# Attention blocks: direct transfers of the split parts, maxima's rows issued by SyncE, and a mask by matmul for the second group of heads

### What is the reference?

```python
h = x @ W1 + b1
h = jnp.swapaxes(h.reshape(B, S, H, 3 * d), 1, 2)
q, k, v = (h[..., :d], h[..., d:2 * d], h[..., 2 * d:])
w = jnp.einsum('bhqd,bhkd->bhqk', q, k) / dk
mask = jnp.tril(jnp.ones((S, S), dtype=x.dtype))
w = jax.nn.softmax(w * mask - (1.0 - mask) * NEG_BIG, axis=-1)
a = jnp.einsum('bhqk,bhkd->bhqd', w, v)
a = jnp.swapaxes(a, 1, 2).reshape(B, S, E)
return a @ Wp + bp
```

### Which lines change?

Buffers QP and KP become one, QK, with q and k side by side. The three parts go from QB straight to the six row blocks of QK by six transfers within SBUF, each issued once its parts are made, the first behind hi, three behind mid and two behind lo; the buffer in DRAM is gone. The maxima's rows are issued by SyncE instead of ScalarE, from a tile of 8x256 instead of 16x128, which takes two transposes instead of one, and in even slots they are made ahead of the low part of the next image's input. For the second group of heads S2 is preset with the mask by three matmuls, and GpSimd's two selections for that group are left out. The raw weights w1 move to another buffer.

```diff
-    bounce = nc.dram_tensor("bounce", [RING, 2, 3, P, S], BF16).ap()
...
-        mB = sb("mB", [TT * HU, 2, 2, P], BF16)
+        mB = sb("mB", [HU, 2, 2, S], BF16)
...
-        QP = sb("QP", [P, RING, HU, S], BF16)
-        KP = sb("KP", [P, RING, HU, S], BF16)
+        QK = sb("QK", [P, RING, HU, 2, S], BF16)
+        QP, KP = QK[:, :, :, 0, :], QK[:, :, :, 1, :]
...
-        w1_sb = QP[:, :, :, :].rearrange("p r h t -> p (r h t)")[:, 0:2 * CH * 3 * E].bitcast(F32).rearrange(
-            "p (c o e) -> p c o e", c=CH, o=3)
...
+        PARTS = QB[:, :, :, :, :].rearrange("p b o s t -> p b (o s) t")
...
+        w1_sb = PT[:, 1, :].rearrange("p (c o e) -> p c o e", c=CH, o=3)
...
+        def parts_sent(eng, u, k, lap):
+
+            if unit_ok(u + 2):
+                need(eng, s_qp[(k + 2) % RING], (lap + (k + 2) // RING + 1) * 96)
...
                     need(pool, s_lo, w - 1)
                     pool.tensor_tensor(QR[:, odd, :, :], QF[:, odd, :, :], QB[:, odd, :, 0, :],
                                        ALU.subtract).then_inc(s_r1, 1)
-                if unit_ok(u):
-                    select(u, 1)
                 if unit_ok(w):
                     need(pool, s_mid, w + 1)
                     pool.tensor_tensor(QB[:, odd, :, 2, :], QR[:, odd, :, :], QB[:, odd, :, 1, :],
...
                     need_sp(s_ac, u - 2)
                     for c, dst in ((0, AU), (1, SC)):
                         sp.dma_start(dst[:, b, :], OS[c:P:2, b, :, :]).then_inc(s_oc[b], 16)
-                if unit_ok(w):
-
-
-                    r = (k + 3) % RING
-                    need_sp(s_scr, (w + 1) * 16)
-                    need_sp(s_p2, (w - 3) * 2)
-                    for o, dst, plan in ((0, QP, ((0, 0, 3, 3), (3, 0, 2, 2), (5, 0, 1, 1))),
-                                         (1, KP, ((0, 0, 1, 3), (3, 1, 1, 2), (5, 2, 1, 1)))):
-                        for at, part0, parts, count in plan:
-                            src = bounce[r, o, part0:part0 + parts].rearrange("s (d h) t -> (s d) (h t)", h=HU)
-                            if parts < count:
-                                src = bounce[r, o, part0:part0 + 1].rearrange(
-                                    "s (d h) t -> s d (h t)", h=HU).to_broadcast([count, D, HU * S])
-                            sp.dma_start(dst[at * D:(at + count) * D, r, :, :], src).then_inc(s_qp[r], 16)
+                if unit_ok(u + 1):
+
+                    need_sp(s_ms, u + 2)
+                    for s in range(2):
+                        sp.dma_start(QP[KQ + s:KQ + s + 1, (k + 1) % RING, :, :],
+                                     mB[:, (k + 1) % 2, s, :]).then_inc(s_mrow, 16)
                 w = u + 4
                 if unit_ok(w):
 
-                    need_sp(s_lo, w + 1)
-                    need_sp(s_qp[k % RING], (lap + (k + 4) // RING) * 96)
-                    sp.dma_start(bounce[k % RING].rearrange("o s p t -> p (o s) t"),
-                                 QB[:, k % 2, :, :, :].rearrange("p o s t -> p (o s) t")).then_inc(s_scr, 16)
+                    send(u, k, s_hi, (w - 3) * 2, ((0, 0, 0),))
+                    send(u, k, s_mid, 0, ((1, 1, 0), (2, 0, 1), (3, 1, 1)))
+                    send(u, k, s_lo, 0, ((4, 2, 0), (5, 0, 2)))
+
+            def send(u, k, made, scored, blocks):
+
+                need_sp(made, u + 5)
+                need_sp(s_p2, scored)
+                for at, q, kk in blocks:
+                    sp.dma_start(QK[at * D:(at + 1) * D, k % RING, :, :, :],
+                                 PARTS[:, k % 2, q:4 + kk:3 + kk - q, :]).then_inc(s_qp[k % RING], 16)
...
-                if unit_ok(u + 1):
-
-                    need_act(s_ms, u + 2)
-                    for s in range(2):
-                        act.dma_start(QP[KQ + s:KQ + s + 1, (k + 1) % RING, :, :].rearrange(
-                            "p h (t q) -> p (h t) q", t=TT), mB[:, (k + 1) % 2, s, :]).then_inc(s_mrow, 16)
                 if unit_ok(u):
                     exponential(u, 1)
                 if unit_ok(w):
 
                     need(act, s_r1, w + 1)
-                    need(act, s_scr, (w - 1) * 16)
+                    parts_sent(act, u, k, lap)
                     nc.scalar.copy(QB[:, odd, :, 1, :], QR[:, odd, :, :]).then_inc(s_mid, 1)
...
                 elif not odd and image_ok(n + 2):
                     low_part(u, n, k)
-                if unit_ok(u + 1):
-
-                    b = (k + 1) % 2
-                    need(dve, s_mt, u + 2)
-                    need(dve, s_mrow, u * 32)
-                    dve.tensor_scalar(mB[:, b, 0, :], S1[0:TT * HU, 1024:1024 + P], -1.0, None, ALU.mult)
-                    dve.drain()
-                    dve.scalar_tensor_tensor(out=mB[:, b, 1, :], in0=S1[0:TT * HU, 1024:1024 + P], scalar=-1.0,
-                                             in1=mB[:, b, 0, :], op0=ALU.mult, op1=ALU.subtract).then_inc(s_ms, 1)
+                if unit_ok(u + 1) and (not unit_ok(u - 2) or odd):
+                    max_rows(u, k)
                 if unit_ok(v):
                     row_max(v, k + 2, 0)
                 if unit_ok(w):
 
                     need(dve, s_qa, (w + 1) * 2)
-                    need(dve, s_scr, (w - 1) * 16)
+                    parts_sent(dve, u, k, lap)
...
 
+            def max_rows(u, k):
+
+                b = (k + 1) % 2
+                need(dve, s_mt, u + 2)
+                need(dve, s_mrow, u * 32)
+                dve.tensor_scalar(mB[:, b, 0, :], S1[0:HU, 1024:1024 + S], -1.0, None, ALU.mult)
+                dve.drain()
+                dve.scalar_tensor_tensor(out=mB[:, b, 1, :], in0=S1[0:HU, 1024:1024 + S], scalar=-1.0,
+                                         in1=mB[:, b, 0, :], op0=ALU.mult, op1=ALU.subtract).then_inc(s_ms, 1)
+
             def normalise(u, n, k):
 
                 need(dve, s_oc[k % 2], n * 32)
                 dve.reciprocal(SC[:, k % 2, :], SC[:, k % 2, :])
                 dve.drain()
+                if k % 2 == 0 and unit_ok(u + 1):
+                    max_rows(u, k)
                 if k % 2 == 0 and image_ok(n + 2):
                     low_part(u, n, k)
...
-                m = mx[:, b, :].rearrange("p (h t) -> p h t", t=TT)[:, GH * g:GH * (g + 1), :]
-                dve.tensor_reduce(m[:, :, 1],
+                m = mx[:, b, :].rearrange("p (t h) -> p t h", t=TT)[:, :, GH * g:GH * (g + 1)]
+                dve.tensor_reduce(m[:, 1, :],
                                   S1[:, 0:1024].rearrange("p (h q) -> p h q", h=GH), AX, ALU.max).then_inc(s_mx, 1)
-                dve.tensor_reduce(m[:, :, 0],
+                dve.tensor_reduce(m[:, 0, :],
                                   S1[:, 1024:1536].rearrange("p (h q) -> p h q", h=GH), AX, ALU.max).then_inc(s_mx, 1)
...
                 if g == 0:
                     need(pe, s_mrow, (u + 1) * 32)
                 need(pe, s_exp, u * 2 + g)
+                if g == 1:
+                    for hh in range(0, GH, 2):
+                        dst = S2[:, hh * S:(hh + 2) * S].rearrange("p (h q) -> p h q", h=2)[:, :, 0:P]
+                        mm(dst, maskb[:, :], identb[:, :].rearrange("p (o q) -> p o q", o=1).to_broadcast([P, 2, P]),
+                           start=True, stop=False, skip_group_check=True)
+                    mm(S2[:, 1024:1536].rearrange("p (h q) -> p h q", h=GH), maskb[:, :],
+                       identb[:, :].rearrange("p (o q) -> p o q", o=1).to_broadcast([P, GH, P]),
+                       start=True, stop=False, skip_group_check=True)
                 for j in range(GH):
                     h = GH * g + j
                     mm(S2[:, j * S:(j + 1) * S], KP[0:KM, k % RING, h, 0:P], QP[0:KM, k % RING, h, :],
-                       start=True, stop=True)
+                       start=(g == 0), stop=True, skip_group_check=True)
                 for j in range(GH):
                     h = GH * g + j
                     ins = mm(S2[:, 1024 + j * P:1024 + (j + 1) * P], KP[0:KM, k % RING, h, P:S],
-                             QP[0:KM, k % RING, h, P:S], start=True, stop=True)
+                             QP[0:KM, k % RING, h, P:S], start=(g == 0), stop=True, skip_group_check=True)
                 ins.then_inc(s_p2, 1)
 
             def weighted(u, n, k, g):
...
                 if g == 0:
                     need(pe, s_os, u)
                     need(pe, s_va, n + 1)
-                need(pe, s_sel, u * 4 + 2 * (g + 1))
+                if g == 0:
+                    need(pe, s_sel, u * 2 + 2)
+                else:
+                    need(pe, s_exp, u * 2 + 2)
                 vb = Va[:, (k // 2) % 2, :, :, :, :]
                 for kt in range(TT):
                     for j in range(GH):
...
                 if unit_ok(u + 1):
 
                     need(pe, s_mx, (u + 2) * 4)
-                    pe.transpose(S1[0:TT * HU, 1024:1024 + P], mx[:, (k + 1) % 2, :], ident[:, :]).then_inc(s_mt, 1)
+                    for tt in range(TT):
```

(5 more changed lines are left out.)

### What does the profiler show before the change?

One profiled execution on the slowest core, in us unless ns is written; L12 is line 12 of the kernel. 1 busy time (PEld: TensorE's weight loads), 2 busy tenths in 40 slices (PEclk: granted clock), 3 DMA queues, 4 the chain that ended last, 5 costly groups with the idle time before them and its releaser, 6 DMA issues.

```text
span 659.1 us, 13476 instructions
## 1 busy us (share of the span) xinstructions
PE 524.2 (80%) x4458; PEld 427.7 (65%) x4458; DVE 412.7 (63%) x746; ACT 311.4 (47%) x496; POOL 313.4 (48%) x431
## 2 busy tenths in 40 slices
PE   2957788688798888878887988687639788999996
PEld 2755677466576666666665656465428678888886
DVE  6584556556667776777677766755525645666554
ACT  1200232534545545544455554244356656778872
POOL 8200322635446454646454654441245545766661
PEclk9987999988989999999899988797858989999999
DMA  8300032333444435443444444433402433444421
GB/s 260 122 0 1 21 109 87 112 115 112 133 121 126 133 114 150 124 138 109 144 114 136 128 131 143 115 94 98 155 17 70 156 100 129 142 153 136 154 83 48
DMA packets 61507, 74.72 MB, mean 113 GB/s; under 512 B 8176, under 2 KB 50848, under 8 KB 61472
## 3 DMA queue, kind: packets, MB, share of 16 engines
q1 hardware_dynamic: 58576, 73.82, 35.8%
q10 hardware_dynamic: 2896, 0.46, 0.4%
HBM read 48.81 MB, written 16.78 MB: 100 GB/s over the span
## 4 chain that ended last, share of the span: by engine, by line
PE 33%; DMA 17%; ACT 13%; DVE 10%; issue 9%; POOL 6%; DVEq 4%; SPq 4%; ACTq 3%; POOLq 0%
DMA KP<-bounce 10%; DMA bounce<-QB 4%; SPq L581 4%; ACT PT L744 3%; DMA QP<-mB 3%; PE PM L1188 2%; ACT S L801 2%; PE PO L1215 2%; PE PO L1293 2%; DVEq L1023 2%; PE PM L1190 2%; PE PM L1189 2%; PE S L1188 2%; POOL QB L450 2%; PE S L1229 2%
## 5 line engine op out<-in xcount | busy, mean ns | idle before, releaser
L477 POOL TENSOR_SCALAR_AFFINE_SELECT PT<-PT 128x512 f32<-128x512 f32 x128 | 78.8, 640 | 111.2 <-ACT PT L744 111.2
L1052 DVE TENSOR_REDUCE mx<-S 128x4 f32<-128x1024 f32 x64 | 78.3, 1224 | 72.2 <-PE S L1259 72.2
L744 ACT ACTIVATE PT<-S 128x1536 f32<-128x1536 f32 x64 | 92.6, 1448 | 34.7 <-PE S L1274 15.0
L444 POOL TENSOR_TENSOR QR<-QF,QB 128x512 f32<-128x512 f32 x32 | 37.4, 1170 | 99.6 <-DVE QB L1000 99.6
L1293 PE MATMUL PO<-PT,Va 128*32 128x256 f32 (+1 forms) x1024 | 57.5, 344 | 11.5 <-POOL PT L477 11.1
L1270 PE MATMUL S<-QP,KP 98*128 98x256 bf16 x256 | 41.6, 288 | 29.2 <-DMA QP<-mB 18.5
L699 ACT ACTIVATE QF<-PM,bqk_sb 128x256 f32<-128x256 f32 x64 | 26.9, 471 | 77.6 <-PE PM L1190 77.4
L492 POOL TENSOR_TENSOR wL<-farena,wH 128x1024 fp32r<-128x1024 f32 x16 | 35.2, 2201 | 45.6 <-ACT wH L764 45.6
L1022 DVE RECIPROCAL SC<-SC 128x256 f32<-128x256 f32 x32 | 55.8, 1744 | 0.1
L1115 DVE TENSOR_TENSOR gL<-S,gH 128x512 fp32r<-128x512 f32 x32 | 22.0, 691 | 50.0 <-ACT gH L805 50.0
L722 ACT COPY OS<-PO 128x512 f32<-128x512 f32 x32 | 18.8, 586 | 71.8 <-PE PO L1293 71.8
(11 more groups left out here) (194 smaller groups left out, 1570.8 us busy)
## 6 DMA issues: line engine op xcount, KB each, us to landing
bounce<-QB SPq DMA_DIRECT2D x32, 384.0 KB, 3.2
farena<-in_wx SPq DMA_DIRECT2D x16, 515.0 KB, 3.7
farena<-in_wx SPq DMA_DIRECT2D x16, 512.0 KB, 3.7
QP<-bounce SPq DMA_DIRECT2D x32, 192.0 KB
KP<-bounce SPq DMA_DIRECT2D x32, 192.0 KB
hN<-in_x SPq DMA_DIRECT2D x8, 512.0 KB, 8.9
QP<-bounce SPq DMA_DIRECT2D x32, 128.0 KB
KP<-bounce SPq DMA_DIRECT2D x32, 128.0 KB
```

The lines of the kernel that those rows point to most:

```text
L444: pool.tensor_tensor(QR[:, odd, :, :], QF[:, odd, :, :], QB[:, odd, :, 0, :], ALU.subtract).then_inc(s_r1, 1)
L477: pool.affine_select(out=v, in_=v, compare_op=ALU.is_ge, fill=0.0, base=0, pattern=[[0, GH], [1, P]], channel_multiplier=-1).then_inc(s_se ...
L744: nc.scalar.activation(PT[:, g, :], S2[:, :], ACT.Exp, scale=float(D) ** -0.5).then_inc(s_exp, 1)
L1052: dve.tensor_reduce(m[:, :, 1], S1[:, 0:1024].rearrange("p (h q) -> p h q", h=GH), AX, ALU.max).then_inc(s_mx, 1)
```

### What were the times without the change?

| | |
|---|---|
| median of 3 runs | 663.69 us (662.96 to 664.98) |
| profiled execution | 660.84 us, span 659.1 us |
| PE busy (matmuls) | 524.2 us, 80% of the span |
| DVE busy | 412.7 us, 63% |
| ACT busy | 311.4 us, 47% |
| POOL busy | 313.4 us, 48% |
| DMA share of the chain that ended last | 17% |
| moved by DMA | 74.72 MB, mean 113 GB/s |
| mean granted TensorE clock | 0.93 of full speed |

### Faster or slower?

The edit saved 3.2% of the run time.

The changed kernel takes 641.62 us (median of 4 runs, 639.21 to 644.79) against 663.33 us before (4 runs): a ratio of 0.9679, 95% interval 0.9633 to 0.9724, so 21.7 us or 3.2% faster. The profiled execution took 641.66 us.

A forecast was written before the change was run, and what follows sets the result against it. The prediction took the attention to be bound by a loop through TensorE and VectorE, broken into by transfers. Its sum, 37 - 17.6 - 6, about 13 us less, gave 650 us, between 633 and 667 us.

The forecast's parts named there:

- 37 us for waits that end: TensorE in the attention: 18.6 us for DRAM blocks, most of 16.6 for rows, half of 7.9 for selections would go.
- 17.6 us for the masks: Mask matmuls on TensorE, between the maxima's first and second scores, on the loop: 0.55 us in each of 32 units.
- 6 us for the wider rows: Second transpose and twice as wide operations on the maxima's rows: an estimated 0.2 us a unit added.
- that the rows land in time: Most of TensorE's 16.6 us for maxima's rows would go, no longer queued behind the DRAM read or ScalarE's work.
- That the transfer waits would go: TensorE's 18.6 us for DRAM blocks and most of 16.6 us for rows end; transfers land almost a slot early.
- That they would come back as time: The ended waits of TensorE in the attention were counted in full as time saved, about 37 us.
- the wait for VectorE's rows, 11.1 us: TensorE's wait for rows VectorE makes would shrink only in even slots, taking back a little more; no size given.
- the strongest way to the other side: Transfer waits only covered VectorE's: 10 us regained, masks cost 17.6 us, near 677 us; slower had chance 0.19.
- The order in even slots: Maxima's rows go ahead of other work on VectorE, shrinking TensorE's 11.1 us wait in even slots; no separate size.
- about 4 us for the selections that they replace: Half of TensorE's 7.9 us waiting for GpSimd's selections would go, as the first group keeps its selection.

### Why the time came out within the range, by other terms than the prediction's

The forecast was 650 us, 13 us less; the kernel takes 641.62 us, 21.7 us less. That this lies within the range is largely luck. The prediction summed 37 us for waits that end, less 17.6 us for the masks and 6 us for the wider rows. The runs, taken in this order, give 2.3 us for the direct transfers (with the wider rows), 26.8 us for the rows' new order and issuer, of which the sum held only that the rows land in time, and 8.7 us lost to the masks: 20.4 us against the 662.04 us of the kernel before beside them.

**The main cause.** The direct transfers and the new handling of the maxima's rows (made ahead of other work in even slots, issued by SyncE) gain together what neither gained when it was brought in by itself. The two without the masks took 632.91 us, where the kernel before took 662.04 us. The transfers alone, with the wider rows and the second transpose that they ask for, took 659.72 us; the rows' order and issuer alone, on the kernel before, 682.59 us (662.54 us without). Two things stood one behind the other in the loop of TensorE and VectorE: blocks and rows that landed late, and right behind them the maxima's rows that VectorE made late. Take the first away and TensorE waits for the second: in the attention (122 to 442 us) its waits for blocks, for rows to land, for VectorE's rows and for GpSimd's selections came to 54.2 us before, and with the transfers alone the last two by themselves to 54.1 us. With the rows' part alone and the read from DRAM left in, TensorE waits 55.4 us for that read; there the rows' issues also stand ahead of the read's in SyncE's queue, so it is not shown that the earlier order by itself would lose. The masks then take 8.7 us of the joint gain back: 641.62 us with them, 632.91 us without.

One even slot shows the step that the order makes. VectorE with the transfers alone (start us, us):

```profile
321.22 1.75 DVE L1020 RECIPROCAL SC<-SC 128x256 f32<-128x256 f32 x1
323.27 0.69 DVE L1034 TENSOR_TENSOR xTL<-PM,xTH 128x512 fp32r<-128x512 f32 x1 [0.31 <-issue]
323.88 0.41 DVE L1026 TENSOR_TENSOR AC<-AU,SC 128x256 f32<-128x256 f32 x1
...
324.69 0.41 DVE L1014 SCALAR_TENSOR_TENSOR mB<-S,mB 8x256 bf16<-8x256 f32 x1
```

and in the changed kernel:

```profile
313.00 1.75 DVE L1018 RECIPROCAL SC<-SC 128x256 f32<-128x256 f32 x1
...
315.48 0.41 DVE L1012 SCALAR_TENSOR_TENSOR mB<-S,mB 8x256 bf16<-8x256 f32 x1
315.82 0.67 DVE L1034 TENSOR_TENSOR xTL<-PM,xTH 128x512 fp32r<-128x512 f32 x1
```

The second half of the rows starts 3.47 us behind the reciprocal's start in the first and 2.48 us in the second. VectorE does the same work in both; only TensorE, which needs the rows, gets them 1.0 us sooner.

**That the transfer waits would go: right.** The 18.6 us for blocks and the 16.6 us for rows to land are gone, in the changed kernel and with the transfers alone.

**That they would come back as time: wrong, and this is the step that failed.** The prediction added up the waits as if each one's end were the end of TensorE's idling, counting 37 us of gain, some 33 of them for waits on transfers, and it took the wait for VectorE's rows, 11.1 us, to shrink in even slots. It grew to 34.7 us in the changed kernel and to 41.7 us with the transfers alone, where the median fell by 2.3 us, with an interval that reaches no change. What the prediction named as the strongest way to the other side, that the transfer waits only covered VectorE's, is what the run showed for this part, but for the clock (below).

**The order in even slots: named, but sized near nothing.** It was a half sentence in the prediction, without a term in the sum. In the changed kernel, undoing order and issue together cost 14.1 us (655.74 us), and undoing the issue alone did not change the time beyond its interval (643.76 us), so with the masks in place the order is about 12 of those 14.1 us. Without the masks the rows' part was worth more, 26.8 us (659.72 to 632.91 us). There the order can hardly be all of it: odd slots, in which the order is the same, got shorter too (11.21 to 10.65 us, even ones 11.08 to 10.30 us), and the waits for GpSimd's selections went from 12.4 to 1.2 us. That ScalarE, no longer issuing the rows, starts its second exponential earlier would explain this, but the issuer was not tried by itself there.

**The masks: right in sign, too large.** 0.55 us a unit, 17.6 us in all, was forecast, against about 4 us for the selections that they replace. In the chain they take 0.24 + 0.22 us, and the unit grows by 0.41 us (10.42 to 10.83), 13 us over 32 units, but the whole kernel by 8.7 us only: behind the 24th unit the kernel with the masks is 4.4 us faster to its end (251.2 against 255.6 us). What they buy, GpSimd's second selection, is worth little in the loop once the rows are early: TensorE waits 1.2 us for selections without them and 0.2 us with them. With the rows late they may still pay: on the kernel before, alone, they took 657.41 us, 0.8% less, and on top of the transfers alone 655.74 us in place of 659.72, where the two intervals just overlap.

**The wider rows and the second transpose** were put at 6 us in all. VectorE's two operations went from 0.27 and 0.28 to 0.41 us each, 0.27 us a unit together, which would be an estimated 8.6 us if all of it stood on the loop; no run measured this cost by itself. It is contained in the 659.72 us of the transfers alone.

**The clock was left out.** Before, four of 22 slots ran at a granted clock of 0.76 to 0.87 and took 12.4 to 14.4 us instead of about 11; after, TensorE had 1.00 throughout from 200 to 400 us. With the direct transfers alone all 22 slots ran at 1.00 too, though TensorE's waits added up to as much as before, and the unit took 11.14 us in place of 11.41 us. The lower clock came back where the rows alone were changed (0.78 to 0.88 in slots of 13.9 to 15.9 us), behind waits for the read from DRAM.

### What carries over to other kernels?

Before adding up waits as gains, ask what stands right behind each of them: a wait that ends last may cover another engine's, and then removing it moves the idle time and not the end. Where two engines feed each other in a loop, look for the small result that one needs and the other makes late, and make it first; here that cost no work and was worth about 12 us in the changed kernel. A part that paid while another wait hid its cost should be tried again without it when that wait is gone: the masks went from a small gain (657.41 against 662.04 us) to a loss of 8.7 us.

### What did the runs show of the hardware?

The direct transfers move fewer bytes in more time of the DMA engines. The total fell from 74.72 to 62.15 MB, but packets rose from 61,507 to 75,172, and the main queue's share of the 16 engines' time from 35.8% of 659.1 us, 236 us, to 44.6% of 639.9 us, 285 us; the small copies AU<-OS beside them landed in 3.9 us instead of 2.6 us (medians). The Trainium skill says in "DMA: Bandwidth & Descriptors", under "Why small descriptors are slow (HBM only)", that transfers within SBUF do not suffer from small pieces. That the engines' time rose while the bytes fell does not look like it, but these two traces are no test of it alone, since the reads from DRAM came in larger pieces. No wait of TensorE in the attention from 122 to 442 us ends on a transfer any more, so no cost of it shows there.
